# Recurrence kernel: key-value products moved from VectorE to GpSimd, initial state placed in column 0 of the ring slot

### What does this kernel compute?

```python
w = exp(-exp(time_decay + tanh(xw @ decay_w1) @ decay_w2))
r, k, v = xr @ Wr.T, xk @ Wk.T, xv @ Wv.T
def step(s, inp):
    k_l, v_l, w_l, r_l = inp
    a = k_l[..., :, None] * v_l[..., None, :]      # key-value products
    out = einsum('bhs,bhst->bht', r_l, faaaa * a + s)
    return a + w_l[..., None] * s, out             # the next state
_, outs = scan(step, s0, (k, v, w, r))
```

### What does the change do?

The products of keys and values leave VectorE. GpSimd makes them, one instruction for each of the 4 value columns of a group (128 x 511), and it may run ahead of VectorE by as many slots as have their values. It waits for `k`, for the slot's DMA, and in the first group for the initial state. The slot is now shifted by one step: column 0 holds the initial state (copied by GpSimd), columns 1 to 511 the products of steps 0 to 510, the decay `wt` is shifted likewise with a zero in column 0, and the scan starts from 0.0. So a scan's output is already the state that precedes each step, `states` loses its extra column, and VectorE does 4 scans and 2 multiplications by `r` in each group.

```diff
-        states = sb("states", [P, VG, T + 1])
+        states = sb("states", [P, VG, T])
...
-        kv_done = flag("kv_done", NGROUP * 2)
+        kv_done = flag("kv_done", NGROUP * VG)
...
-                            sp.dma_start(ring[:, j % SLOTS, i], spread(c, VG * q + i)).then_inc(vb_in[j % SLOTS].sem, 16)
+                            sp.dma_start(ring[:, j % SLOTS, i, 1:], spread(c, VG * q + i)).then_inc(vb_in[j % SLOTS].sem, 16)
...
-                leave(it, ("w", c), wt[:, c % 2], ACT.Exp, exp_done, bias=va[:, TDECAY, c:c + 1])
+                take(act, it, ("w", c))
+                nc.scalar.activation(wt[:, c % 2, 1:], bank(it, ("w", c))[:, 0:T - 1], ACT.Exp,
+                                     bias=va[:, TDECAY, c:c + 1]).then_inc(exp_done.sem, 1)
                 act.wait_ge(exp_done.sem, exp_done.at(of, c + 1))
-                nc.scalar.activation(wt[:, c % 2], wt[:, c % 2], ACT.Exp, scale=-1.0).then_inc(w_ready.sem, 1)
+                nc.scalar.activation(wt[:, c % 2, 1:], wt[:, c % 2, 1:], ACT.Exp, scale=-1.0).then_inc(w_ready.sem, 1)
...
                     act.wait_ge(rs_ready.sem, rs_ready.at(it, 2 * NGROUP))
+                    act.wait_ge(column_ready.sem, column_ready.at(it, NGROUP))
...
-            def column(it, j):
+            def products(it, j):
                 c, q = j // GROUPS, j % GROUPS
+                slot, h = j % SLOTS, c % 2
                 if j == 0:
                     pool.wait_ge(s0_ready.sem, s0_ready.at(it, 1))
-                pool.wait_ge(rs_ready.sem, rs_ready.at(it, 2 * j))
+                if q == 0:
+                    pool.wait_ge(k_ready.sem, k_ready.at(it, c + 1))
+                pool.wait_ge(vb_in[slot].sem, vb_in[slot].at(it, (j // SLOTS + 1) * VG * 16))
                 pass_gate(pool)
-                nc.gpsimd.tensor_copy(states[:, :, 0], srow[:, c, VG * q:VG * q + VG]).then_inc(column_ready.sem, 1)
+                nc.gpsimd.tensor_copy(ring[:, slot, :, 0], srow[:, c, VG * q:VG * q + VG]).then_inc(column_ready.sem, 1)
+                for i in range(VG):
+                    nc.gpsimd.tensor_tensor(ring[:, slot, i, 1:], ring[:, slot, i, 1:], kt[:, h, 0:T - 1],
+                                            ALU.mult).then_inc(kv_done.sem, 1)
...
-                for j in range(3 * GROUPS + 1):
-                    column(it, j)
+                for j in range(NGROUP - 1):
+                    products(it, j)
                 root(it + 1, 0)
-                for j in range(3 * GROUPS + 1, NGROUP):
-                    column(it, j)
+                products(it, NGROUP - 1)
                 root(it, 1)
...
                 if q == 0:
-                    dve.wait_ge(k_ready.sem, k_ready.at(it, c + 1))
-                dve.wait_ge(vb_in[s].sem, vb_in[s].at(it, (j // SLOTS + 1) * VG * 16))
-                for i in range(2):
-                    part = ring[:, s, 2 * i:2 * i + 2]
-                    nc.vector.tensor_tensor(part, part, kt[:, h:h + 1].broadcast_to([P, 2, T]),
-                                            ALU.mult).then_inc(kv_done.sem, 1)
-                if q == 0:
                     dve.wait_ge(w_ready.sem, w_ready.at(it, c + 1))
...
+                dve.wait_ge(column_ready.sem, column_ready.at(it, j + 1))
                 for i in range(VG):
-                    dve.wait_ge(kv_done.sem, kv_done.at(it, 2 * j + i // 2 + 1))
-                    nc.vector.tensor_tensor_scan(states[:, i, 1:], wt[:, h], ring[:, s, i],
-                                                 srow[:, c, VG * q + i:VG * q + i + 1],
+                    dve.wait_ge(kv_done.sem, kv_done.at(it, VG * j + i + 1))
+                    nc.vector.tensor_tensor_scan(states[:, i], wt[:, h], ring[:, s, i], 0.0,
                                                  ALU.mult, ALU.add).then_inc(scan_done.sem, 1)
...
-                dve.wait_ge(column_ready.sem, column_ready.at(it, j + 1))
                 for i in range(2):
                     dve.wait_ge(scan_done.sem, scan_done.at(it, VG * j + 2 * i + 2))
-                    nc.vector.tensor_tensor(ring[:, s, 2 * i:2 * i + 2], states[:, 2 * i:2 * i + 2, 0:T],
+                    nc.vector.tensor_tensor(ring[:, s, 2 * i:2 * i + 2], states[:, 2 * i:2 * i + 2],
                                             rt[:, h:h + 1].broadcast_to([P, 2, T]), ALU.mult).then_inc(rs_ready.sem, 1)
```

More of the change, by code:

```diff
@@ L136, in build @@
         xc = ya
-        sxc = states[:, :, 1:]
+        sxc = states
         xk2 = gate
@@ L267, in spread @@
             step = rows.ap[0][0]
-            return bass.AP(rows.tensor, rows.offset + (Q * (v % VG) + v // VG) * step, [[GROUPS * step, P // S], [0, S], [1, T]])
+            return bass.AP(rows.tensor, rows.offset + (Q * (v % VG) + v // VG) * step, [[GROUPS * step, P // S], [0, S], [1, T - 1]])
         block = ctx.enter_context(nc.Block())
@@ L655, in group @@
                     dve.wait_ge(rs_ready.sem, rs_ready.at(it, 2 * j))
+                if j == 0:
+                    dve.wait_ge(xr2_ready.sem, xr2_ready.at(it, 0))
+                dve.wait_ge(column_ready.sem, column_ready.at(it, j + 1))
                 for i in range(VG):
-                    dve.wait_ge(kv_done.sem, kv_done.at(it, 2 * j + i // 2 + 1))
-                    nc.vector.tensor_tensor_scan(states[:, i, 1:], wt[:, h], ring[:, s, i],
-                                                 srow[:, c, VG * q + i:VG * q + i + 1],
+                    dve.wait_ge(kv_done.sem, kv_done.at(it, VG * j + i + 1))
+                    nc.vector.tensor_tensor_scan(states[:, i], wt[:, h], ring[:, s, i], 0.0,
                                                  ALU.mult, ALU.add).then_inc(scan_done.sem, 1)
                 if q == 0:
+                    dve.wait_ge(k_ready.sem, k_ready.at(it, c + 1))
                     dve.wait_ge(r_ready.sem, r_ready.at(it, c + 1))
                     nc.vector.tensor_tensor(rk[:], rt[:, h], kt[:, h], ALU.mult).then_inc(rk_ready.sem, 1)
-                dve.wait_ge(column_ready.sem, column_ready.at(it, j + 1))
                 for i in range(2):
                     dve.wait_ge(scan_done.sem, scan_done.at(it, VG * j + 2 * i + 2))
-                    nc.vector.tensor_tensor(ring[:, s, 2 * i:2 * i + 2], states[:, 2 * i:2 * i + 2, 0:T],
+                    nc.vector.tensor_tensor(ring[:, s, 2 * i:2 * i + 2], states[:, 2 * i:2 * i + 2],
                                             rt[:, h:h + 1].broadcast_to([P, 2, T]), ALU.mult).then_inc(rs_ready.sem, 1)
@@ L708, in _ @@
             nc.vector.memset(hid2[DD + DM:], 0.0).then_inc(zeros_ready.sem, 1)
+            nc.vector.memset(wt[:, :, 0], 0.0).then_inc(zeros_ready.sem, 1)
             nc.vector.memset(gate[:], 0.0).then_inc(xk2_ready.sem, 1)
@@ L719, in _ @@
                     it = layer * B + b
-                    dve.wait_ge(s0_ready.sem, s0_ready.at(it, 1))
                     for c in range(CT):
@@ L946, in _ @@
             mixes(0, CT + 3, 2 * CT + 2)
-            pe.wait_ge(zeros_ready.sem, 1)
+            pe.wait_ge(zeros_ready.sem, 2)
             project_w(None, 0, 0)
```

### What does the profiler show before the change?

One profiled execution on the slowest core, in us unless ns is written; L12 is line 12 of the kernel. 1 busy time (PEld: TensorE's weight loads), 2 busy tenths in 40 slices (PEclk: granted clock), 3 DMA queues, 4 the chain that ended last, 5 costly groups with the idle time before them and its releaser, 6 DMA issues.

```text
span 1900.4 us, 16154 instructions
## 1 busy us (share of the span) xinstructions
PE 1592.4 (84%) x4418; PEld 627.8 (33%) x4418; DVE 1734.9 (91%) x1966; ACT 544.0 (29%) x755; POOL 218.4 (11%) x168
## 2 busy tenths in 40 slices
PE   5898797887888888986989879788888888888699
PEld 2233342333333333332333334223333333333233
DVE  5999989999899988999889997999889999899982
ACT  2032231423223321332313223142223333132231
POOL 0011101110011100110001110111001110012000
PEclk9899898998999998998989989899899889898799
DMA  7355223551345413456135523455135641455611
GB/s 296 107 141 144 74 82 104 145 145 55 89 128 146 124 44 97 124 156 207 66 106 137 145 66 95 109 142 140 44 91 131 152 113 44 108 136 146 206 44 45
DMA packets 94593, 222.16 MB, mean 117 GB/s; under 512 B 7328, under 2 KB 7840, under 8 KB 88096
## 3 DMA queue, kind: packets, MB, share of 16 engines
q1 hardware_dynamic: 80144, 190.25, 36.3%
q10 hardware_dynamic: 14400, 31.46, 5.2%
HBM read 78.03 MB, written 12.58 MB: 48 GB/s over the span
## 4 chain that ended last, share of the span: by engine, by line
DVE 46%; issue 30%; PE 20%; DMA 2%; DVEq 1%; ACT 1%; SPq 0%; POOL 0%; ACTq 0%; POOLq 0%
DVE states L658 17%; DVE ring L667 10%; DVE ring L650 7%; PE work L810 5%; PE pbonus L885 4%; PE py L885 3%; PE py L895 2%; PE work L819 1%; DVE stats L694 1%; DVE stats L761 1%; DVE xr L685 1%; DVE rt L606 1%; PE py L918 1%; DVE xres L758 1%; DMA mw<-in_maa_w 1%
## 5 line engine op out<-in xcount | busy, mean ns | idle before, releaser
L658 DVE TENSOR_TENSOR_SCAN states<-wt,srow,ring 128x512 f32<-128x512 f32 x512 | 614.5, 1260 | 0.0
L650 DVE TENSOR_TENSOR ring<-ring,kt 128x1024 f32<-128x1024 f32 x256 | 300.7, 1214 | 30.9 <-issue 30.9
L558 POOL COPY states<-srow 128x4 f32<-128x4 f32 x128 | 190.3, 1487 | 1197.7 <-DVE ring L667 1195.0
L918 PE MATMUL py<-ring,cst 128*32 128x512 f32 x1024 | 166.7, 728 | 182.8 <-DVE ring L667 182.6
L667 DVE TENSOR_TENSOR ring<-states,rt 128x1024 f32<-128x1024 f32 x256 | 298.9, 1207 | 0.0
L810 PE MATMUL work<-xa,wa 128*128 128x512 f32 x264 | 145.1, 699 | 3.1 <-DVE xa L612 3.1
L810 PE MATMUL work<-mix_v,wa 128*128 128x512 f32 x264 | 123.6, 612 | 0.2 <-DVE mix_v L612 0.2
L810 PE MATMUL work<-mix_k,wa 128*128 128x512 f32 x264 | 122.3, 606 | 0.2 <-DVE mix_k L612 0.2
L819 PE MATMUL work<-wf,ya 128*128 128x512 f32 x256 | 119.8, 617 | 0.0
L819 PE MATMUL work<-wf,kk 128*128 128x512 f32 x256 | 117.6, 603 | 0.0
L918 PEld LDWEIGHTS py<-ring,cst 128*32 128x32 f32 x1024 | 21.4, 115 | 290.4 <-DVE ring L667 266.9
(11 more groups left out here) (112 smaller groups left out, 1906.6 us busy)
## 6 DMA issues: line engine op xcount, KB each, us to landing
ring<-vt SPq DMA_DIRECT2D x512, 256.0 KB
wf<-in_weights_f SPq DMA_DIRECT2D x35, 1024.0 KB, 9.8
wa<-in_weights_a SPq DMA_DIRECT2D x12, 1024.0 KB, 12.7
mix_k<-out ACTq DMA_DIRECT2D x8, 1024.0 KB, 11.5
out<-xres ACTq DMA_DIRECT2D x8, 1024.0 KB, 4.3
xres<-out ACTq DMA_DIRECT2D x8, 1024.0 KB, 5.2
mw<-in_maa_w SPq DMA_DIRECT2D x3, 1280.0 KB, 7.6
mix_k<-in_x ACTq DMA_DIRECT2D x1, 1024.0 KB, 6.5
```

The costliest lines, as they stand in the source:

```text
L558: nc.gpsimd.tensor_copy(states[:, :, 0], srow[:, c, VG * q:VG * q + VG]).then_inc(column_ready.sem, 1)
L650: nc.vector.tensor_tensor(part, part, kt[:, h:h + 1].broadcast_to([P, 2, T]), ALU.mult).then_inc(kv_done.sem, 1)
L658: nc.vector.tensor_tensor_scan(states[:, i, 1:], wt[:, h], ring[:, s, i], srow[:, c, VG * q + i:VG * q + i + 1], ALU.mult, ALU.add).then_i ...
L918: ins = nc.tensor.matmul(py[c % 2][Q * i:Q * (i + 1), :], cst[:, REDUCE, Q * q:Q * (q + 1)], ring[:, j % SLOTS, i], start=q == 0, stop=q = ...
```

### How long did it take before?

| | |
|---|---|
| time, median of 2 runs | 1903.55 us (1902.73 to 1904.36) |
| span of the profiled execution | 1900.4 us |
| VectorE (DVE) busy | 1734.9 us, 91%, 1966 instructions |
| TensorE (PE) busy | 1592.4 us, 84%, 4418 matmuls |
| ScalarE (ACT) busy | 544.0 us, 29% |
| GpSimd (POOL) busy | 218.4 us, 11%, 168 instructions |
| chain that ended last | DVE 46%, issue 30%, PE 20%, DMA 2% |

### Did it help?

Run time went up by 7.9%.

The changed kernel takes 2054.28 us (median of 2 runs, 2052.51 to 2056.04) against 1903.55 us. The ratio is 1.079, 95% interval 1.077 to 1.081: 151 us slower.

A forecast was written before the change was run, and what follows sets the result against it. VectorE was taken to bound every iteration's 16 groups, with GpSimd's products adding to its time: 11.9 instead of 9.4 us per group, 320 us over 128 groups. 1904 + 320 - 50 = about 2175 us, range 2040 to 2320.

The forecast's parts named there:

- the held-up copies: GpSimd's four-element copies under VectorE's products and first scan, ending with them: read as both operations keeping GpSimd out until they end.
- The price of a product: A 128x511 product on GpSimd, priced by no row: estimated at 1.2 us, twice VectorE's pace of 0.6 us.
- what it takes from VectorE: In each group, GpSimd's four products add 4.8 us to VectorE's 7.1 us instead of hiding under the scans.
- less 50 us in all: About 50 us back: first groups prepared during the mixing stretch, some products passing while VectorE reads PSUM, takes statistics or waits.
- Forecast +271: Whole kernel: 320 us more over 128 groups, about 50 us back, from 1904 to about 2175 us.
- the 294 counted: VectorE's saving from losing the products, counted through a group's 9.4 us leaving 7.1 us of scans and multiplications, over 128 groups.
- The strongest way to the other side: Scans let GpSimd through, four products fit under 4.8 us of scans, TensorE bounds: about 1780 us; chance of faster 0.14.
- TensorE and DMA had room: Whole kernel: DMA and TensorE, busy 1592 us, were said to have room at the slower pace.

### Why was the prediction right in direction and too high in size?

**The main cause, shown.** The kernel became 151 us slower because GpSimd's products and VectorE's instructions with two inputs in SBUF hardly run at the same time; they take turns, and instruction by instruction their ends alternate. Four scans that take 4.56 us with no products beside them took 8.57 us beside four products, and over the whole kernel the 512 scans went from 614.5 to 856.7 us and the 256 multiplications by r from 298.9 to 406.9 us, which is more than the 300.7 us of products that VectorE was rid of. Three runs pin it down. With the products alone put back on VectorE the kernel took 1871.9 us, so their place on GpSimd costs 182 us. With four products per group on GpSimd that nobody waits for, added to the old kernel, the time rose by 338 us, and VectorE never waited for GpSimd there, so no dependence is needed. With the scan's decay operand read from a bank of PSUM instead of SBUF, and the products still on GpSimd, the time fell to 1801 us, from the 2045 us of a kernel in which that bank was freed alike and the operand stayed in SBUF, and the scans fell from 1721 to 1206 ns.

**Reading the held-up copies was right.** The prediction took a copy of four elements that needs 0.19 us alone, but lasted 2.16 us behind VectorE's products and 1.18 us behind one scan, as a sign that both operations keep GpSimd out. It follows from this that a scan, though it takes twice as long as a multiplication of as many elements (1.20 against 0.60 us), leaves no room in between, and that held. The Trainium skill, GPSIMD Engine Reference, section 8 (Key points), says that GpSimd shares its SBUF interfaces with VectorE and is in contention with instructions that have two SBUF inputs. The traces agree: an addition with both operands in SBUF went from 0.69 to 1.04 us beside a product, a multiplication with one in PSUM stayed at 0.68 us.

**The price of a product was right, what it takes from VectorE was not.** The estimate was twice VectorE's pace, 1.2 us for a product on GpSimd, and alone it takes 1.24. No row of the old kernel gave that factor of two. By the Trainium skill, the same page, section 3.1 (Elementwise), an add of 2048 float32 elements takes 4497 ns on GpSimd, or as an estimate 1.1 us for 511; the measured 1.24 us is near that. The prediction then added the full 1.2 us of each product to VectorE, less 50 us in all, about 1.1 us for each of 512. That is the step that failed. Where four products met four scans, each cost VectorE (8.57 - 4.56) / 4 = 1.00 us, so a fifth of a product's time runs beside VectorE's work. Some products met waits, statistics and reads of PSUM and cost nothing. Against the kernel with the products back, the stretch is 272.5 us of scans, 107.6 us of multiplications by r, and about 69 us of smaller instructions (that part taken against the kernel before): 449 us, or 0.88 us for each product. The difference, 564 expected and 449 measured, is 115 us: about 102 us because a product took 1.00 and not 1.2 us from VectorE, and 13 us because the products that met nothing saved 63 us (512 at 1.00 us, less 449) where 50 were allowed.

**A gain was overlooked.** The prediction had no term for the new layout. The scan no longer takes its initial value from SBUF, and with that one operand replaced by a constant in the old kernel the scans fell from 1260 to 1204 ns and the time from 1904.05 to 1871.99 us. That is 32 us of the miss.

**Sum.** Forecast +271; less 115 for the smaller stretch, less 32 for the scan's operand: +124. The rest, up to +151, is 27 us, and two things make up nearly all of it. In the new layout VectorE is busy for 1704.5 us with the products and for 1423.2 us with none at all, so taking them out saves it 281 us and not the 294 counted; and its idle time grew by 13 us.

**The strongest way to the other side did not come.** It needed the scans to let GpSimd through. When they were made to do so by an operand in PSUM, the kernel took 1801 us, near the 1780 us that this rival named. That nearness is in part luck: the rival had TensorE as the bound, but VectorE was 88% busy there and TensorE 85%, and VectorE's multiplications by r were still stretched.

**TensorE and DMA had room, as said.** TensorE was 80% busy after the change, and without any products the same schedule ran in 1697 us. GpSimd waited 497.5 us for the slots' DMA in the changed kernel, but little of it reached VectorE, which waited 13.5 us in all for GpSimd's copies and products.

### What carries over to other kernels?

Before work goes from VectorE to GpSimd, look in the trace for short GpSimd instructions issued under VectorE's long ones. If they end exactly when VectorE's instruction does, expect turns, as here. Then the move pays only if VectorE gives up more time than GpSimd's instruction holds it for (here 0.59 us of VectorE's work given up for each product, about 0.88 taken). Which operands lie in SBUF matters as much as which engine works; try one operand in PSUM before giving up such a move. And price a change in its parts: here the layout alone was worth 1.7%, hidden under a move that cost 9.7% of the better kernel.

### What did the runs show of the hardware that was not expected?

- A scan of 128x512 float32 costs 56 ns more when its initial value is a column of SBUF than when it is a constant: 1260 against 1204 ns, 32 us over 512 scans.
- GpSimd got in between scans that follow each other at once: in the kernel before, a copy begun with the first of four scans ended with it, after 1.18 us. Between two multiplications of 1.2 us that follow each other at once, such a copy did not get in and took 2.16 us. What makes this difference was not tried.
- Not only two-input operations are stretched. The multiplication of a 128x128 constant by a column, with a single tensor input in SBUF, went from 281 to 1042 ns in the changed kernel (8 instructions, 6 us in all), while statistics over 128x512 stayed at 674 ns. The Trainium skill, GPSIMD Engine Reference, section 8 (Key points), names VectorE's 2-port performance mode as the other case of contention. The stretch fits that, but no run here varied the mode. The column that this multiplication reads from SBUF is not enough to explain it: 11 operations with one operand in PSUM, one in SBUF and such a column kept their 0.74 to 0.75 us beside products.
